# A two-layer graph network on one core: the order of work in the first two iterations

## The chip, the cores and the metric

The kernel runs on one NeuronCore of a Trainium2 chip. The core has five engines with instruction streams of their own, which meet only in semaphores: TensorE (matrix products and transposes, results to PSUM), VectorE, ScalarE, GpSimd, and SyncE (SP), which here only issues transfers. Each engine takes its instructions in the order in which they are written, so one that waits holds all behind it. The metric is the device time of one execution in microseconds (us), lower is better.

## The reference, cut to what matters

The input x is 64 batches of 128 tokens with 128 features. Two residual layers follow: multi-head attention under a mask, and a graph convolution with four small LSTMs.

```python
h = relu(layernorm(x));  x = x + attention(h, W_qkv, adj)      # 4 heads of 32, masked by adj == 0
h = relu(layernorm(x))
h = relu(adj @ (h @ Wg0 + bg0));  h = relu(adj @ (h @ Wg1 + bg1))
for p in 1..4:                   # windows of p tokens; weights Wih[p-1], Whh[p-1], both 512 x 128
    h[last token of each window] = last state of an LSTM over the window
x = x + h
```

Everything is float32. The LSTMs need the weights of all p transposed, and before them comes the graph part, which needs the attention's output.

## The kernel before, in words

The 64 batches form 16 groups of 4 (512 columns, one PSUM bank). A pipeline over the groups (`pipeline`, `Step`) does attention and graph layers: iteration k projects group k to q, k and v, puts its scores into PSUM banks 0 to 3 (`psS`), applies softmax and attention to group k-1, runs the graph layers of group k-2 and the first LSTM of group k-3, and transposes the normalized group k+1. Iterations 0 and 1 (`s.prep`) are filling iterations with code of their own, `fill(s)` on TensorE and on ScalarE; all later ones share `iteration(s)`. After the pipeline come the LSTM steps (`walk`), most of the run.

The order on each engine is written out by hand, and the order in the text is the order of execution. What matters around the change:

- **Normalization of a group g.** VectorE takes the moments (`moments(0, g, ...)`: bn_stats at L1059, bn_aggr at L1064, both x4), GpSimd computes rstd (`rsqrt`, L510 and L512), and then X is normalized into `xn`: groups 0 and 1 on VectorE (`normalize`, L1070), groups from 2 on by GpSimd (`first_norm`, L520). TensorE transposes `xn` (`transposed`, L739, into `psB` or `psK`), ScalarE reads the result twice (`read_hT`, L613 to `hT`, L614 to `hT_hi`), and VectorE makes the rest `hT_lo` from the difference (`split_hT`, L1077).
- **Projections.** `value(s)` (L936) needs `hT`; `project` (L761, q and k) needs `hT_hi` and `hT_lo`.
- **Weights.** There are eight, numbered m: 0 to 3 are Wih of the four p, 4 to 7 Whh. They are staged by two transfers of 1 MB into the last part of X (`wst`), because that part is not yet in use; the loads of x's last groups wait until all are transposed. Each takes four transposes on TensorE (`transpose_weight`, L739), one read by ScalarE to W_hi (`read_weight`, L563) and one difference by VectorE to W_lo (`split_weight`, L1083). Their banks (`psW`) are, for 0 to 3, the banks 0 to 3 of the scores; for 4 to 7 the banks 6, 4, 7 and 6 again.
- **Masks and scores.** `put_mask` (L848) opens the banks of the scores, and in the filling iterations waits for `w_lo_done`, the count of weights split, since the banks were theirs; `scores()` (L843) follow. Then VectorE takes row maxima and differences (`shift`, L1133 and L1135), ScalarE exp (L568), TensorE transposes the probabilities by halves (`transpose_prob`, L739), ScalarE reads them (`read_probT`, L563), and TensorE multiplies with v (`attend`, L830).
- **The start of each stream.** SP issues x's group 0, adj, waits for group 0, then Wih, group 1, Whh, six rows of biases and the other groups, each when the one before has landed. TensorE transposes adj and the biases, group 0, makes row sums of adj (L904), and then transposes weights 0 and 1 once Wih has landed; weights 2 and 3 come in `fill` between group 0's projections and group 1's transposes. ScalarE reads the weights at the matching places. VectorE, behind the preparation of W_qkv's low part, takes the moments of group 1 before `split_hT(1, 0)`, splits weights 0 and 1, normalizes group 1, splits weights 2 and 3, prepares the biases, and enters the pipeline, whose iteration 0 begins with the moments of group 2.

Of the kernel before, what the change touches and what calls it, by code (L numbers as in the profile page):

```python
# [16 lines left out]
MAX_SKIP = 4  # L17


def gnn_block(  # L20
# [177 lines left out]
    with ExitStack() as ctx:  # L198
# [106 lines left out]
        psX = {True: psK, False: psB}  # L305
# [8 lines left out]
        x_loaded = sem("x_loaded")  # L314
# [141 lines left out]
        @block.sync  # L456
        def _(sp):
            def load(g):
                sp.dma_start(X[:, ds(g * GB, GB), :],
                             x[ds(g * GB, GB), :, :].rearrange("b n d -> n b d")).then_inc(x_loaded, 16)  # L460


            load(0)
            sp.dma_start(adj_sb[:], adj).then_inc(w_loaded, 16)
            sp.wait_ge(x_loaded, 16)
            sp.dma_start(wst[0], Wih.rearrange("p (c j) i -> j (p c) i", j=P)).then_inc(wih_loaded, 16)
            load(1)
            sp.dma_start(wst[1], Whh.rearrange("p (c j) i -> j (p c) i", j=P)).then_inc(whh_loaded, 16)
            sp.wait_ge(bg_zeroed, 1)
            for row in range(0, ROWS, PART):  # L470
                sp.dma_start(bg_rows[row:row + 1, 0, :], bg0.rearrange("(a n) -> a n", a=1)).then_inc(bg_loaded, 16)
                sp.dma_start(bg_rows[row:row + 1, 1, :], bg1.rearrange("(a n) -> a n", a=1)).then_inc(bg_loaded, 16)
            with sp.Fori(2, EARLY) as g:
                sp.wait_ge(x_loaded, g * 16)
                load(g)
            sp.wait_ge(wT_done, 2 * MAX_SKIP)
            with sp.Fori(EARLY, GROUPS) as g:
                sp.wait_ge(x_loaded, g * 16)
                load(g)

            def store(g):
                sp.dma_start(out[ds(g * GB, GB), :, :].rearrange("b n d -> n b d"),
                             X[:, ds(g * GB, GB), :]).then_inc(out_stored, 16)

            with sp.Fori(0, GROUPS - OUT_GROUPS) as g:
                sp.wait_ge(out_ready, g + 1)
                store(g)
            for g in range(GROUPS - OUT_GROUPS, GROUPS, 2):
                sp.wait_ge(out_ready, g + 1)
                store(g)  # L490
            sp.wait_ge(out_stored, 16 * GROUPS)
# [60 lines left out]
        def _(act):  # L552
# [8 lines left out]
            def read(to, psum, done, count, ready, func=ACT.Copy):  # L561
                act.wait_ge(done, count)
                a_.activation(to, psum, func).then_inc(ready, 1)  # L563
# [47 lines left out]
            def read_hT(psum, count, par):  # L611
                act.wait_ge(xnT_done, count)
                a_.activation(hT, psum, ACT.Relu).then_inc(hT_ready, 1)  # L613
                a_.activation(hT_hi[:, par, :], psum, ACT.Relu).then_inc(hT_hi_ready, 1)  # L614

            def read_weight(m):

                read(W_hi[:, m // MAX_SKIP, m % MAX_SKIP, :], psW(m), wT_done, m + 1, w_hi_done)
# [1 line left out]
            act.wait_ge(w_loaded, 16 * 5)  # L620
            a_.activation(wqk_hi[:], wqk_raw, ACT.Copy).then_inc(wqk_hi_ready, 1)
            read_hT(psB, 1, 0)
            read_weight(0)
            read_weight(1)

            def last_iteration(k):

# [24 lines left out]
            def fill(s):  # L652

                k = s.k
                read_v(s)
                read(qT[:], psQ, q_done, k + 1, q_ready)
                read(kT[:], psK, k_done, k + 1, k_ready)
                if not s.mid:
                    read_weight(2)
                    read_weight(3)  # L660
                read_hT(psX[s.back], k + 2, 1 - s.par)
                if s.mid:
                    exp(s, 0)
                    for m in s.weights:
                        if m == s.weights[3]:
                            read_probT(s, 0)
                        read_weight(m)
                    exp(s, 1)
                    read_probT(s, 1)
# [64 lines left out]
        def _(pe):  # L734
# [173 lines left out]
                transposed(psW(m), w).then_inc(wT_done, 1)  # L908


            pe.wait_ge(wih_loaded, 16)
            transpose_weight(0)
            transpose_weight(1)

            def last_iteration(s):

                k = s.k
# [21 lines left out]
            def fill(s):  # L939

                k = s.k
                value(s)
                pe.wait_ge(hT_lo_ready, k + 1)
                if not s.mid:
                    pe.wait_ge(wqk_ready, 1)
                interleave([], project(s, psQ, 0, q_done))
                interleave([], project(s, psK, D, k_done))
                if not s.mid:
                    transpose_weight(2)
                    pe.wait_ge(sums_ready, 1)  # L950
                    transpose_weight(3)

                pe.wait_ge(xn_ready, k + 2)
                transposed(psX[s.back], xn).then_inc(xnT_done, 1)
                if s.mid:

                    pe.wait_ge(whh_loaded, 16)
                    pe.wait_ge(q_ready, k + 1)
                    pe.wait_ge(v_ready, k + 1)
                    for m in s.weights:  # L960
                        if m == s.weights[2]:
                            pe.wait_ge(hT_hi_ready, k + 2)
                        if m == s.weights[3]:
                            transpose_prob(s, 0)
                            pe.wait_ge(w_lo_done, m - 2)
                        transpose_weight(m)
                    pe.wait_ge(q_ready, k + 1)
                    pe.wait_ge(w_lo_done, 2 * MAX_SKIP - 2)
                    interleave([], attend(s, 0))
                    transpose_prob(s, 1)  # L970
                else:
                    pe.wait_ge(w_lo_done, 2)
                put_mask((0, 1))
                if s.mid:
                    pe.wait_ge(probT_ready, k * 2)
                    pe.wait_ge(k_ready, k + 1)
                    interleave(attend(s, 1), [lambda h=h: put_mask((h,)) for h in (2, 3)])
                else:
                    pe.wait_ge(w_lo_done, MAX_SKIP)
                    put_mask((2, 3))  # L980
                pe.wait_ge(k_ready, k + 1)
                scores()
# [71 lines left out]
        def _(dve):  # L1054
# [25 lines left out]
            def split_weight(m):  # L1080
# [13 lines left out]
            v_.tensor_copy(bias_2[:], ps[:, 2, P:P + 2 * C]).then_inc(prep_done, 1)  # L1094
            dve.wait_ge(wqk_hi_ready, 1)
            v_.tensor_tensor(wqk_lo[:], wqk_raw, wqk_hi[:].bitcast(F32), ALU.subtract).then_inc(wqk_ready, 1)
            dve.wait_ge(x_loaded, 32)
            moments(0, 1, stats1, var1)
            split_hT(1, 0)

            dve.wait_ge(sums_done, 1)
# [2 lines left out]
            mid, end = slice(PART, 2 * PART), slice(2 * PART, ROWS)  # L1104
            v_.tensor_tensor(sums_parts[mid, :], ps[mid, 3, 0:N], sums_parts[mid, :].bitcast(F32), ALU.subtract)\
                .then_inc(sums_ready, 1)
            split_weight(0)
            split_weight(1)
            dve.wait_ge(xnT_done, 1)
            normalize(0, 1, xn, rstd1, xn_ready)  # L1110
            split_weight(2)
            split_weight(3)
            v_.tensor_tensor(bias[:], bias_2[:, 0:C], bias_2[:, C:2 * C], ALU.add).then_inc(bias_ready, 1)
            dve.wait_ge(bias_ready, 1)
            v_.tensor_scalar(half_bias[:], bias[:, 0:GATES], 0.5, None, ALU.mult)
# [237 lines left out]
```

## Time and profile before

| | |
|---|---|
| median of 3 runs | 537.26 us (537.23 to 538.68) |
| the profiled execution's own time | 531.79 us |
| its span, first to last instruction | 530.0 us |
| TensorE busy | 496.4 us (94%) |
| VectorE busy | 409.3 us (77%) |
| ScalarE busy | 343.1 us (65%) |
| GpSimd busy | 150.1 us (28%) |

The profile is of one execution. A span starts at the first instruction, and all positions below are microseconds from there. Busy shares are averages over stages with different limits, so a share says little on what a change in one stage is worth. For that the chain of waits is read: it follows the work that ended last back, at each step to what released it.

### The profile page before, as it was taken

The page shows a single profiled execution, that of the slowest core. Times are in us where ns is not written, and L with a number is a line of the kernel's source. Part 1 is how long each engine was busy: PE and PEld are TensorE (multiplying, and loading weights), DVE is VectorE, ACT ScalarE, POOL GpSimd, SP SyncE. Part 2 cuts the span into 40 slices and gives each one's busy share as a digit, 9 for nine tenths or more (in the row PEclk, how much of TensorE's full clock was granted, in tenths as well). Part 3 has the DMA queues.
Part 4 walks back from the last instruction along what each step waited for, and adds up shares of the span by engine and source line. Part 5 has one row for each costly group of instructions (what it writes and reads, how often), then busy time and mean ns, then how long its engine had stood idle before and what let it go on. Part 6 is the DMA issues. An engine that isn't in the chain of part 4 may idle for free.

```text
span 530.0 us, 9995 instructions
## 1 busy us (share of the span) xinstructions
PE 496.4 (94%) x3464; PEld 429.9 (81%) x3464; DVE 409.3 (77%) x929; ACT 343.1 (65%) x561; POOL 150.1 (28%) x167
## 2 busy tenths in 40 slices
PE   3787999999999999999998899999999999999994
PEld 2577888888888888888888787888999987888884
DVE  3856887788777977788665678888888879986875
ACT  2456766686667766686656776777776757665551
POOL 2434325442545335442101012111222122222211
PEclk9999999999999999999998999999999999999998
DMA  7332000000000000000000000000000000000225
GB/s 213 98 99 80 22 2 1 2 0 0 0 0 0 0 0 0 0 0 0 2 1 1 1 1 0 2 0 1 1 1 1 0 2 0 1 0 1 80 80 158
DMA packets 18778, 11.29 MB, mean 21 GB/s; under 512 B 662, under 2 KB 17724, under 8 KB 18748
## 3 DMA queue, kind: packets, MB, share of 16 engines
q1 hardware_dynamic: 17052, 10.03, 6.7%
q10 hardware_dynamic: 1696, 0.87, 0.6%
q8 instruction: 17, 0.28, 0.2%
q14 instruction: 13, 0.11, 0.1%
HBM read 6.70 MB, written 4.19 MB: 21 GB/s over the span
## 4 chain that ended last, share of the span: by engine, by line
PE 71%; DVE 14%; ACT 7%; issue 4%; DMA 2%; POOL 1%; DVEq 0%; ACTq 0%; SPq 0%; POOLq 0%
PE ps L894 25%; PE ps L830 10%; PE ps L739 7%; PE ps L750 6%; DVE S_hi L1208 3%; PE ps L843 3%; PE ps L771 3%; PE ps L787 3%; PE ps L848 2%; PE ps L936 2%; DVE arena L1195 2%; PE ps L761 2%; PE ps L804 2%; PE ps L802 2%; PE ps L803 2%
## 5 line engine op out<-in xcount | busy, mean ns | idle before, releaser
L599 ACT ACTIVATE arena<-ps,bias 128x512 f32<-128x512 f32 (+1 forms) x207 | 121.2, 625 | 45.4 <-PE ps L894 43.6
L563 ACT ACTIVATE arena<-ps 128x512 f32<-128x512 f32 (+1 forms) x112 | 77.6, 720 | 49.0 <-PE ps L750 42.3
L543 POOL TENSOR_TENSOR arena<-arena 128x512 f32<-128x512 f32 (+1 forms) x36 | 43.5, 1208 | 179.6 <-ACT arena L599 179.6
L894 PE MATMUL ps<-H_hi,W_hi 128*128 128x512 f32 (+2 forms) x207 | 75.6, 365 | 3.3 <-DVE S_lo L1210 2.2
L894 PE MATMUL ps<-H_lo,W_hi 128*128 128x512 f32 (+2 forms) x207 | 74.8, 362 | 0.0
L894 PE MATMUL ps<-H_hi,W_lo 128*128 128x512 f32 (+2 forms) x207 | 74.8, 361 | 0.0
L830 PEld LDWEIGHTS ps<-arena 128*128 128x128 f32 x512 | 64.1, 191 | 12.7 <-issue 8.5
L830 PE MATMUL ps<-arena 128*128 128x33 f32 x512 | 63.5, 269 | 3.6 <-ACT arena L563 2.0
L510 POOL TENSOR_TENSOR veps<-mv,eps 128x4 f32<-128x4 f32 x32 | 11.7, 365 | 183.9 <-DVE mv L1064 183.9
L520 POOL TENSOR_SCALAR arena<-X,mv,rstd 128x128 f32<-128x128 f32 x56 | 59.4, 1071 | 1.5
L739 PE MATMUL ps<-ident,arena 128*128 128x128 f32 x384 | 50.3, 279 | 7.7 <-POOL arena L520 2.7
L1195 DVE TENSOR_TENSOR arena<-arena 128x512 f32<-128x512 f32 (+1 forms) x53 | 34.0, 642 | 23.8 <-ACT arena L585 23.8
L894 PE MATMUL ps<-S_lo,W_hi 128*128 128x512 f32 (+1 forms) x144 | 51.9, 360 | 0.0
L894 PE MATMUL ps<-S_hi,W_lo 128*128 128x512 f32 (+1 forms) x144 | 51.9, 360 | 0.0
L894 PE MATMUL ps<-S_hi,W_hi 128*128 128x512 f32 (+1 forms) x144 | 51.8, 360 | 0.0
L739 PEld LDWEIGHTS ps<-ident,arena 128*128 128x128 f32 x384 | 44.4, 155 | 9.1 <-POOL arena L520 3.2
L585 ACT ACTIVATE arena<-arena 128x512 f32<-128x512 f32 (+1 forms) x57 | 32.3, 567 | 26.6 <-DVE arena L1188 26.3
L894 PEld LDWEIGHTS ps<-H_hi,W_hi 128*128 128x128 f32 x207 | 39.0, 188 | 10.4 <-DVE S_lo L1210 3.0
L894 PEld LDWEIGHTS ps<-H_hi,W_lo 128*128 128x128 f32 x207 | 39.0, 188 | 5.3
L894 PEld LDWEIGHTS ps<-H_lo,W_hi 128*128 128x128 f32 x207 | 39.0, 188 | 4.9
L1135 DVE TENSOR_TENSOR arena<-ps,rmax 128x1024 f32<-128x1024 f32 x32 | 39.2, 1224 | 1.1
L750 PEld LDWEIGHTS ps<-adjT,arena 128*128 128x128 f32 x256 | 31.9, 195 | 9.4 <-ACT arena L563 7.6
(105 smaller groups left out, 981.6 us busy)
## 6 DMA issues: line engine op xcount, KB each, us to landing
X<-in_x_dram SPq DMA_DIRECT2D x16, 256.0 KB, 2.8
out_dram<-X SPq DMA_DIRECT2D x14, 256.0 KB, 2.4
out_dram<-X ACTq DMA_DIRECT2D x2, 256.0 KB, 3.9
arena<-in_L_gnn_W_dram ACTq DMA_DIRECT2D x1, 128.0 KB, 3.1
wg<-in_L_gnn_Wg_dram ACTq DMA_DIRECT2D x2, 64.0 KB, 2.3
bg_rows<-in_L_gnn_bg_dram SPq DMA_DIRECT2D x6, 0.5 KB
wv<-in_L_gnn_W_dram ACTq DMA_DIRECT2D x1, 64.0 KB, 3.1
adj_sb<-in_adj_dram SPq DMA_DIRECT2D x1, 64.0 KB, 3.3
```

Source lines behind the costliest of these rows:

```text
L520: l = g_.tensor_scalar(xn[:, b, :], X[:, ds(g * GB + b, 1), :].rearrange("p a d -> p (a d)"), mv[:, 0, b, 0:1], rstd[:, 0, b:b + 1], ALU.s ...
L543: g_.tensor_tensor(ig[:, it.buf, 0:w], sig_i[:, it.buf, 0:w], tanh_g[:, it.buf, 0:w], ALU.mult)\
L563: a_.activation(to, psum, func).then_inc(ready, 1)
L585: a_.activation(tanh_c[:, it.buf, 0:width(it.p)], slot(cell, it), ACT.Tanh).then_inc(tanhs, 1)
L599: a_.activation(to[:, it.buf, 0:w], ps[:, 4 * it.par + j, 0:w], func, bias=bias[:, col:col + 1])\
L739: last = nc.tensor.transpose(to[:, b * P:(b + 1) * P], src[:, b, :], ident[:])
L750: l = mm(to[:, b, :], h[:, b * D:(b + 1) * D], adjT[:], start=True, stop=True)
L771: l = mm(psA[:, b * D:(b + 1) * D], u1T[:, b * N:(b + 1) * N], wg[:, 0, :], start=False, stop=b == GB - 1)
L830: l = mm(psO[:, half, o * (HD + 1):(o + 1) * (HD + 1)], probT[:, h, b * N:(b + 1) * N], v_sb[:, 1 - s.par, b, h, :], start=True, stop=True)
L894: l = mm(o, wt, v, start=m == 0, stop=m == len(terms) - 1)
L1135: v_.tensor_tensor(prob.rearrange("p (c n) -> p c n", n=N)[:, part, :], s3[:, part, :], rmax[:, part].unsqueeze(2).to_broadcast([P, 2 * GB ...
L1195: v_.tensor_tensor(h_f[:, it.buf, 0:w], sig_o[:, it.buf, 0:w], tanh_c[:, it.buf, 0:w], ALU.mult)\
```

## The change

Four streams are reordered; no instruction is added or taken away. On SP, x's group 1 is issued ahead of Wih. On VectorE, `split_hT(1, 0)` and the adj sums go ahead of group 1's moments, group 1's normalization ahead of all weight splits, and weights 0 to 3 are split together behind it. On TensorE, weights 0 to 3 all stand in iteration 0 behind group 0's projections and group 1's transposes; in iteration 1, weights 4 and 5 stand ahead of group 2's transposes, and 6 and 7 behind them as before. ScalarE's reads follow TensorE's order.

```diff
 # SP
             sp.wait_ge(x_loaded, 16)
+            load(1)
             sp.dma_start(wst[0], Wih...).then_inc(wih_loaded, 16)
-            load(1)
             sp.dma_start(wst[1], Whh...).then_inc(whh_loaded, 16)
 # ScalarE
             read_hT(psB, 1, 0)
-            read_weight(0)
-            read_weight(1)
 # ScalarE, fill
                 read(kT[:], psK, k_done, k + 1, k_ready)
+                if s.mid:
+                    for m in s.weights[:2]:
+                        read_weight(m)
+                read_hT(psX[s.back], k + 2, 1 - s.par)
                 if not s.mid:
-                    read_weight(2)
-                    read_weight(3)
-                read_hT(psX[s.back], k + 2, 1 - s.par)
+                    for m in s.weights:
+                        read_weight(m)
                 if s.mid:
                     exp(s, 0)
-                    for m in s.weights:
+                    for m in s.weights[2:]:
                         if m == s.weights[3]:
                             read_probT(s, 0)
                         read_weight(m)
 # TensorE
-            pe.wait_ge(wih_loaded, 16)
-            transpose_weight(0)
-            transpose_weight(1)
 # TensorE, fill
                 interleave([], project(s, psK, D, k_done))
-                if not s.mid:
-                    transpose_weight(2)
-                    pe.wait_ge(sums_ready, 1)
-                    transpose_weight(3)
+                if s.mid:
+                    pe.wait_ge(whh_loaded, 16)
+                    pe.wait_ge(v_ready, k + 1)
+                    pe.wait_ge(q_ready, k + 1)
+                    for m in s.weights[:2]:
+                        transpose_weight(m)
                 pe.wait_ge(xn_ready, k + 2)
                 transposed(psX[s.back], xn).then_inc(xnT_done, 1)
-                if s.mid:
-                    pe.wait_ge(whh_loaded, 16)
-                    pe.wait_ge(q_ready, k + 1)
-                    pe.wait_ge(v_ready, k + 1)
+                if not s.mid:
+                    pe.wait_ge(wih_loaded, 16)
                     for m in s.weights:
+                        if m == s.weights[3]:
+                            pe.wait_ge(sums_ready, 1)
+                        transpose_weight(m)
+                if s.mid:
+                    for m in s.weights[2:]:
                         if m == s.weights[2]:
                             pe.wait_ge(hT_hi_ready, k + 2)
 # VectorE
-            dve.wait_ge(x_loaded, 32)
-            moments(0, 1, stats1, var1)
             split_hT(1, 0)
...
-            split_weight(0)
-            split_weight(1)
+            dve.wait_ge(x_loaded, 32)
+            moments(0, 1, stats1, var1)
             dve.wait_ge(xnT_done, 1)
             normalize(0, 1, xn, rstd1, xn_ready)
-            split_weight(2)
-            split_weight(3)
+            for m in range(MAX_SKIP):
+                split_weight(m)
```

## Rows read from the trace of the kernel before

**Rows 1.** The page: busy time and share; TensorE's busy tenths in 40 slices.
```profile
PE 496.4 (94%) x3464; PEld 429.9 (81%) x3464; DVE 409.3 (77%) x929; ACT 343.1 (65%) x561; POOL 150.1 (28%) x167
...
PE   3787999999999999999998899999999999999994
```

**Rows 2.** The chain of waits, 0 to 60 us: start, duration, what.
```profile
0.73 3.44 DMA X<-in_x_dram
...
4.25 6.58 DMA X<-in_L_gnn_Wih_dram
...
10.87 1.97 PE ps L739 x8
...
17.06 1.29 DVE W_lo L1083 x2
...
19.31 0.87 DVE stats L1059 x4
...
22.43 3.15 POOL arena L520 x4
...
25.62 0.67 PE ps L739 x4
...
27.40 0.95 ACT arena L568
...
28.86 1.90 DVE W_lo L1083 x3
...
30.87 1.94 PE ps L830 x16
```

**Rows 3.** The timeline, 0 to 30 us: start, duration, engine, line, operation.
```profile
5.16 1.56 SPq L459 DMA_DIRECT2D X<-in_x_dram  x1
...
8.08 1.11 PE L739 MATMUL ps<-ident,arena 128*128 128x128 f32 x4 [2.26 <-DVE arena L1070]
...
9.72 0.59 ACT L614 ACTIVATE S_hi<-ps 128x512 fp32r<-128x512 f32 x1
...
11.76 0.87 DVE L1059 BATCH_NORM_STATS2 stats<-X 128x6 f32<-128x128 f32 x4 [2.97 <-DMA X<-in_x_dram]
...
12.63 1.87 PE L936 MATMUL ps<-wv,arena 128*128 128x128 f32 x8
...
12.96 0.66 DVE L1077 TENSOR_TENSOR S_lo<-arena,S_hi 128x512 fp32r<-128x512 f32 x1
...
13.54 0.28 DVE L1102 CAST sums_parts<-ps 96x128 fp32r<-96x128 f32 x1
13.76 1.01 POOL L512 TENSOR_TENSOR rstd<-veps,minus_half 128x4 f32<-128x4 f32 x1
13.85 0.28 DVE L1105 TENSOR_TENSOR sums_parts<-ps,sums_parts 32x128 fp32r<-32x128 f32 x1
...
14.17 1.29 DVE L1083 TENSOR_TENSOR W_lo<-ps,W_hi 128x512 fp32r<-128x512 f32 x2
...
15.37 1.10 DVE L1070 TENSOR_SCALAR arena<-X,mv,rstd 128x128 f32<-128x128 f32 x4
...
15.75 1.03 PE L739 MATMUL ps<-ident,X 128*128 128x128 f32 x8
...
16.62 0.60 PE L739 MATMUL ps<-ident,arena 128*128 128x128 f32 x4
...
20.05 1.16 PE L936 MATMUL ps<-wv,arena 128*128 128x128 f32 x8
```

**Rows 4.** The timeline where exp meets the weights' reads.
```profile
28.23 1.57 ACT L563 ACTIVATE W_hi<-ps 128x512 fp32r<-128x512 f32 x3
...
28.40 1.09 PE L739 MATMUL ps<-ident,arena 128*128 128x128 f32 x8 [0.29 <-ACT arena L568]
...
29.66 1.06 ACT L563 ACTIVATE arena<-ps 128x1024 f32<-128x1024 f32 x1
```

**Rows 5.** Windows: busy by engine, granted clock (PEclk), DMA share.
```profile
23.00:25.50 2.50, 0.00 (x0) 0.00 (x0) 2.47 (x3) 0.54 (x1) 2.50 (x4) 1.00 0.35 105
```

More of the change, by code:

```diff
@@ L947, in fill @@
                 interleave([], project(s, psK, D, k_done))
-                if not s.mid:
-                    transpose_weight(2)
-                    pe.wait_ge(sums_ready, 1)
-                    transpose_weight(3)
+                if s.mid:
[4 more added lines that the diff above has]
+                        transpose_weight(m)
                 pe.wait_ge(xn_ready, k + 2)
                 transposed(psX[s.back], xn).then_inc(xnT_done, 1)
+                if not s.mid:
+                    pe.wait_ge(wih_loaded, 16)
+                    for m in s.weights:
+                        if m == s.weights[3]:
+                            pe.wait_ge(sums_ready, 1)
+                        transpose_weight(m)
                 if s.mid:
-                    pe.wait_ge(whh_loaded, 16)
-                    pe.wait_ge(q_ready, k + 1)
-                    pe.wait_ge(v_ready, k + 1)
-                    for m in s.weights:
+                    for m in s.weights[2:]:
                         if m == s.weights[2]:
```

## The prediction

> **What bounds the kernel now.** I read the page first: TensorE is busy 94% of the span, but its row of tenths opens with 3, 7, 8, 7 [rows 1]. Over most of the span TensorE is the bound and no waiting is left to win; the change touches the first two iterations, about 31 us, where it still idles. Only that stretch needs working out, and what it gains or loses there is handed on whole: once the loop runs, TensorE has no slack in which a late start could be caught up.
>
> Next the chain of waits from the start [rows 2]. It goes through Wih's transfer (landed at 10.83), the transposes of weights 0 and 1, group 0's value and projection matmuls, and the last two weights' splits on VectorE, which end at 18.35. From there it stays on VectorE: biases and bg_parts, then the moments of group 2 at 19.31. Then GpSimd's rsqrt and its slow normalization (3.15 us), group 2's transposes at 25.62, ScalarE's reads of them, exp of the first half of the scores to 28.34, and the attention matmuls of the first half (line 830) at 30.87. So the question is not when TensorE gets to the weights, but when VectorE has split weight 3 and comes to the moments of group 2: from 18.35 on one serial chain leads to 30.87.
>
> Last the timeline of the first 30 us, engine by engine [rows 3], for durations and for what each engine has queued.
>
> **The transfers.** x1 is now issued in Wih's place, at 4.25 (it was issued at 5.16 and landed, by the start of its moments, at 11.7) [rows 2, 3]. Bounds for its landing: the 3.4 us that x0 took from issue gives 7.7; Wih's own 6.6 us gives 10.8. I take 7.7, its position now being first. It makes no difference: VectorE first wants it at 11.5 (below). Wih goes behind it; the two together ended at 11.7 before, so Wih lands by about 11.7. It was needed at 10.87 and is now needed at 16.4: 4.7 us of cover. Whh and the loads behind it stay where they are in SP's queue: the bias rows' loads and load(2) come behind the same number of bytes as before, so group 2 is there when its moments start, now later.
>
> **Group 1's chain to its transposes.** All durations are taken start to start from [rows 3]. hT_hi of group 0 ends at 10.31, and VectorE used to be stuck then, waiting for x1 ahead of the hT split. Now it splits at 10.33; split to sums copy takes 0.58, to the subtraction 0.31, and 0.32 more to the next instruction: the moments of group 1 start at 11.54. From their start to the end of rstd it was 11.76 to 14.77, or 3.01: now 14.55. VectorE is idle and waiting, so it normalizes at 14.58 and ends at 15.68 (1.10), where before two weight splits held it and the normalization ran from 15.37 to 16.47. TensorE transposes group 1 at 15.74, in place of 16.62: **0.88 earlier**. That is the gain.
>
> **What it costs.** All four weights of Wih now come behind that. At the faster rate the four transposes of group 1 take 0.66 [rows 2], to 16.40, and a weight each 0.5 (eight in 1.03, [rows 3]), so the transposes stay ahead of ScalarE. ScalarE: the two reads of hT take 1.09 (26.31 to 27.40), 16.42 to 17.51; the first weight read ends 0.50 later at 18.01, the rest follow at 0.5 [rows 4]. VectorE splits from 18.03. Two splits take 1.29, three 1.90 [rows 2], so each further one 0.61 and four 2.51: the last ends at **20.54, against 18.35, 2.19 later**. Before, two of the four had been split at 14.17, in time in which VectorE was waiting for rstd, and only two came behind group 1's transposes; two splits more (1.22) and the reads of hT (1.09), which now precede the weights' reads on ScalarE, outweigh the 0.88. The masks and scores of group 0 wait for these splits and shift likewise.
>
> **Everything to exp shifts by the same 2.19.** The moments of group 2 stand behind the splits in VectorE's order: 19.31 becomes 21.50; the normalization on GpSimd ends at 27.8, group 2's transposes run at 27.8, exp of the first half ends at 30.53. Group 0's score maxima and differences wait for its scores and shift by the same; they lay on VectorE beside GpSimd's normalization and still do. Nothing in this stretch waits on a transfer, so nothing absorbs.
>
> **Step 1 gives a little back.** Weights 4 and 5 now run between the projections and group 2's transposes, where TensorE was empty (23.00 to 25.50, no matmul, [rows 5]) and ScalarE nearly so. With the shift the projections end near 25.2, the two weights take 1.0, and their reads end near 27.0, before the transposes at 27.8: hidden, cost zero. What leaves the chain is two weight reads between exp and the read of probT. But these reads (28.34 to 29.80) mostly lay beside the eight probT transposes of the first half, which run 28.40 to 29.49 [rows 4] whatever ScalarE does. From the end of exp to the attention matmuls it was 2.53; now 0.05 to the transposes, 1.09 for them, 0.02, 1.06 for ScalarE's read [rows 4], 0.13 to the matmuls: 2.35. The gain is **0.18**. Bounds: nothing, if the split of weight 5 rather than this read ends that wait, to 1.0, both reads taken out in full. I take 0.18, since it comes from rows in series. Behind 30.87 VectorE, ScalarE and TensorE keep their order, and weight 7's read and split follow probT's read as before.
>
> Sum: +2.19 - 0.18 = **+2.0 us**. The profiled execution took 531.79 around a span of 530.0; it would take 533.8. The timed runs have a median of 537.26, 5.5 above the profiled one; the shift in the start is a matter of durations that the same engines have in both, so I add it: **539.3 us**, 0.37% slower. What can be told from no change here is 0.3%, or 1.6 us.
>
> **TensorE's rate in the start.** The granted clock stands at 1.00 throughout [rows 5], but the same transposes take 1.11 for four at 8.08 and 0.60 for four at 16.62, and the value matmuls 1.87 for eight at 12.63 against 1.16 for eight at 20.05 [rows 3]. So I read the matmuls until about 14.2 as at the lower of the two levels (1.2 GHz), whatever the column says. After the change TensorE runs the value matmuls from 9.85 to about 11.7, the projections from there to 13.1 (14.3 if all still slow), then nothing until 15.74. Before, it ran unbroken from 10.87. The empty stretch of 2.7 us before 25.62 was followed by four transposes in 0.67 [rows 2], so a pause of 1.4 to 2.6 is likely survived. If it isn't: four transposes in 1.11, and weights at 0.98 each (eight in 1.97, [rows 2]) end at 20.8 instead of being hidden behind ScalarE's reads; weight 3 is split at 22.1: 1.6 more.
> By the Trainium skill (TensorE: Matmul & The Clock Gate, "Part 1: The HAM clock gate") the slow clock is the default and activity releases it; by this rule moving work away from ahead of the pause can only make the release less sure, and gives that 1.6. That the early durations are long agrees with it; no row shows a pause as early as this one.
>
> **Rivals.**
> 1. The slow rate persists, or returns, at 15.74: +2.0 + 1.6 = +3.6, 540.9. For: early durations, the new pause. Against: the 2.7 us pause that did no harm. 0.12.
> 2. More is given back in step 1: ScalarE turns out to be what bounds it and both reads count whole (1.0), with perhaps the maxima and moments overlapping better: +2.19 - 1.0 = +1.2, 538.5. For: on the chain ScalarE and VectorE W_hi/W_lo pieces stand there. Against: the probT transposes can't start before exp ends. 0.22, and this, with what lies a few tenths to either side of zero, is the case of "same".
> 3. The other side, faster: the chain from 19.31 on is governed by group 1's arrival and not by the splits. Then 0.88 is won in step 0, and 1.0 in step 1: -1.9, 535.4. It decides at the moments of group 2: faster if they start before about 19.0. For: group 1 is no doubt ready earlier, and TensorE's first work no longer waits 1.3 us for Wih. Against: in VectorE's order four splits stand ahead of these moments, and the scores' banks are the weights' banks, so no mask can go in before. 0.08.
> The forecast itself, +1.6 to +2.6: 0.58.
>
> **How the numbers follow.** Slower by over 0.3% (above 538.87): the forecast, rival 1, and a small part of rival 2, 0.70; from this I take 0.02 for a forecast that is a few tenths too high, which leaves 0.68. Same: rival 2 and that rest, 0.24. Faster: 0.08. The forecast lies only 0.4 us above the bound, so a mis-sized term of half a microsecond alone turns "slower" into "same". Range: down to 537.4, where rival 2 gives back all its pieces and the shift is nearly gone; up to 541.0, which holds rival 1: 537.4 to 541.0.
>
> **What would show it right or wrong.** In the changed profile: x1 landed before 11; VectorE's hT split at 10.3 and the moments of group 1 at 11.5; group 1's transposes at 15.7; the last of four splits at 20.5; the moments of group 2 at 21.5; first attention matmuls at 32.9 (30.87 before); weights 4 and 5 transposed before group 2 without anything waiting for them. The transposes at 15.7 lasting 0.6 or 1.1 decides rival 1. It is wrong if the moments of group 2 start at or before 19.3, if the matmuls at line 830 start before 31.5, or if two microseconds lost there are found again later, for instance as a shorter iteration 2 or 3.

## The result and the profile after

The changed kernel is slower: 540.18 us median of 22 runs, against 535.09 for 22 runs of the kernel before beside it. The ratio is 1.0073, with a 95% interval of 1.0045 to 1.0100, or 3.9 us (2.4 to 5.4). The times lie in groups (below), so a median can jump from one group to the next: the medians are 5.1 us apart, the means 3.6 (539.24 and 535.63). The forecast was +2.0 us. The changed kernel's profiled execution took 536.52 around a span of 534.7, 4.7 more than that of before.

The times do not scatter evenly, and the mean granted clock of each execution sorts them: the changed kernel's are 534.86 at 0.993, 535.9 to 536.9 at 0.986 to 0.989, and 541.2 to 542.7 at 0.970 to 0.977, with two in between (538.67 and 539.22). Ratios and clock counts in this document leave out executions over 1.5% above the fastest of their kernel, five in the experiments' table (564.56, 561.5 and 617.77 at mean clocks of 0.848, 0.846 and 0.753, and two near 541.1), while medians are over all. So two profiles must be compared position by position, and the clock must be looked at beside the chain.

The chain of waits of the changed kernel (start, duration, what); in between, from 21.40 on, it has the same links as before:

```profile
19.18 2.22 DMA X<-in_x_dram
21.40 0.86 DVE stats L1061 x4
...
24.50 3.15 POOL arena L520 x4
27.69 0.67 PE ps L740 x4
...
29.47 0.95 ACT arena L568
...
32.77 1.94 PE ps L831 x16
...
36.98 1.04 PE ps L831 x4
...
49.12 1.94 PE ps L831 x16
```

Against [rows 2] the moments of group 2 are 2.09 later (21.40 for 19.31), group 2's transposes 2.07 (27.69 for 25.62), the first attention matmuls 1.90 (32.77 for 30.87). The view names a transfer of x as what released the moments at 21.40, but group 2 had landed before: its load is the one issued at 12.56 and landed at 15.89, and in an experiment below its moments start at 16.08. The moments come 0.98 behind the last split here and 0.96 before (18.35 to 19.31), so VectorE's own order decides them. The same matmuls of the next group, further down the chain of the kernel before:

```profile
34.92 0.60 PE ps L830 x4
...
44.23 1.94 PE ps L830 x16
```

They are 2.06 later at 36.98, and 4.89 later at 49.12 (44.23 before). Between these two positions 2.8 us were lost in work that the change doesn't touch. The four matmuls at 36.98 take 1.04 instead of 0.60. Windows of the changed kernel, busy time by engine (PE, PEld, DVE, ACT, POOL), then the granted clock (1.00 is 2.4 GHz, 0.50 is 1.2), DMA share and GB/s:

```profile
34.00:36.00 2.00, 2.00 (x17) 1.66 (x16) 1.89 (x13) 0.25 (x2) 0.81 (x2) 0.83 0.22 66
36.00:45.00 9.00, 8.65 (x58) 7.29 (x57) 3.47 (x7) 0.83 (x1) 3.56 (x5) 0.50 0.30 88
45.00:46.00 1.00, 1.00 (x7) 0.88 (x6) 1.00 (x4) 0.29 (x1) 0.00 (x0) 0.72 0.77 229
```

The same stretch of the kernel before:

```profile
36.00:45.00 9.00, 6.32 (x73) 5.61 (x72) 7.64 (x19) 3.98 (x6) 3.00 (x5) 1.00 0.32 93
```

From about 35.3 to 45.5 TensorE was granted 0.50, 1.2 in place of 2.4 GHz, and its 8.65 us busy carried 58 matmuls where 6.32 had carried 73. The busy time misleads: busier, with less done. The profiled execution of before is not free of low stretches either: its clock is 0.50 for 3.4 us between 283 and 288. That cost it 0.2 us (its attention matmuls there are 8.32 apart, 281.27 and 289.59, against 8.13 in the changed kernel). Behind 60 us the distance of the two stays nearly what it was at 49.12: 4.90 at 265 (269.93 for 265.03) and 4.7 at the end.

The timeline of the changed kernel, for the steps of iteration 0:

```profile
9.99 2.07 PE L933 MATMUL ps<-wv,arena 128*128 128x128 f32 x8 [0.26 <-ACT arena L613]
10.46 0.69 DVE L1079 TENSOR_TENSOR S_lo<-arena,S_hi 128x512 fp32r<-128x512 f32 x1 [1.56 <-ACT S_hi L614]
...
11.69 0.87 DVE L1061 BATCH_NORM_STATS2 stats<-X 128x6 f32<-128x128 f32 x4
...
14.47 1.11 DVE L1072 TENSOR_SCALAR arena<-X,mv,rstd 128x128 f32<-128x128 f32 x4 [1.49 <-POOL rstd L512]
...
15.64 0.66 PE L740 MATMUL ps<-ident,arena 128*128 128x128 f32 x4 [1.02 <-DVE arena L1072]
...
16.13 1.91 PE L740 MATMUL ps<-ident,X 128*128 128x128 f32 x16
...
17.30 2.08 ACT L563 ACTIVATE W_hi<-ps 128x512 fp32r<-128x512 f32 x4
17.94 2.48 DVE L1085 TENSOR_TENSOR W_lo<-ps,W_hi 128x512 fp32r<-128x512 f32 x4 [2.36 <-ACT W_hi L563]
...
25.05 1.06 PE L740 MATMUL ps<-ident,X 128*128 128x128 f32 x8
```

Group 1's moments wait for no transfer, its transposes start 0.98 earlier (15.64 for 16.62), and then VectorE, idle for 2.36, starts four splits in a row that end at 20.42 (18.35 before). Weights 4 and 5 run at 25.05 in the empty stretch.

### The profile page after: what moved, and what is told of

It is laid out like the page before. It is cut to its first block, busy times and chain, and to the rows that moved or that the text cites. A ratio compares the mean times of both kernels' runs of the same rounds, so it can differ in the third digit from the quotient of the medians.

```text
span 534.7 us, 9995 instructions
## 1 busy us (share of the span) xinstructions
PE 500.7 (94%) x3464; PEld 432.1 (81%) x3464; DVE 409.5 (77%) x929; ACT 343.2 (64%) x561; POOL 149.8 (28%) x167
## 3 DMA queue, kind: packets, MB, share of 16 engines
HBM read 6.70 MB, written 4.19 MB: 20 GB/s over the span
## 4 chain that ended last, share of the span: by engine, by line
PE 70%; DVE 13%; ACT 7%; issue 4%; DMA 2%; SPq 1%; POOL 1%; DVEq 0%; ACTq 0%; POOLq 0%
PE ps L895 25%; PE ps L831 10%; PE ps L740 7%; PE ps L751 6%; PE ps L844 3%; DVE S_hi L1208 3%; PE ps L772 3%; PE ps L788 3%; PE ps L849 2%; DVE arena L1195 2%; DMA X<-in_x_dram 2%; PE ps L933 2%; PE ps L762 2%; PE ps L805 2%; PE ps L803 2%
## 5 line engine op out<-in xcount | busy, mean ns | idle before, releaser
L831 PEld LDWEIGHTS ps<-arena 128*128 128x128 f32 x512 | 65.9, 196 | 13.0 <-issue 8.7
L831 PE MATMUL ps<-arena 128*128 128x33 f32 x512 | 65.0, 273 | 3.3 <-ACT arena L563 2.4
L568 ACT ACTIVATE arena<-arena 128x1024 f32<-128x1024 f32 x32 | 33.6, 1049 | 11.6 <-DVE arena L1135 10.9
L1133 DVE TENSOR_REDUCE rmax<-ps 128x8 f32<-128x1024 f32 x32 | 39.0, 1218 | 1.4 <-PE ps L844 0.9
```

The source lines that it names most:

```text
L568: a_.activation(part, part, ACT.Exp, scale=SCALE).then_inc(exp_ready, 1)
L831: l = mm(psO[:, half, o * (HD + 1):(o + 1) * (HD + 1)], probT[:, h, b * N:(b + 1) * N], v_sb[:, 1 - s.par, b, h, :], start=True, stop=True)
L1133: v_.tensor_reduce(rmax[:, part], s3[:, part, :], AX_X, ALU.max).then_inc(max_ready, 1)
```

## The experiments

Theory: the chain is 1.9 to 2.1 longer because all four weights stand behind group 1's transposes, and on top TensorE, supplied in smaller pieces with more pauses, is granted 1.2 GHz for ten microseconds or more in more of the executions. (From 10.87 to the first attention matmuls TensorE waits five times, 4.7 us in all, before; from 9.99 seven times, 6.7 us, in the changed kernel. Its longest pause there is 1.57, against 2.72 before, so the pauses are more, not longer.) Each variant ran in 12 executions; variants measured together share a chip and the executions of the kernel before, of which there are three sets. "Clock" is the mean granted clock of an execution.

| kernel | median, us | ratio to before | clock 0.985 or lower / 0.990 or higher |
|---|---|---|---|
| before, three sets | 533.98 to 534.17 | 1 | 35 / 52 of 98 |
| changed | 540.18 | 1.0073 (1.0045 to 1.0100) | 13 / 1 of 22 |
| changed, again | 541.32 | 1.0106 (1.0067 to 1.0144) | 9 / 0 of 12 |
| changed, iteration 0's part only | 540.96 | 1.0090 (1.0054 to 1.0125) | 9 / 2 of 11 |
| before, with iteration 1's part | 535.39 | 1.0025 (0.9992 to 1.0058) | 4 / 4 of 11 |
| before, x1 and its moments first | 535.57 | 1.0025 (0.9990 to 1.0060) | 6 / 4 of 12 |
| changed, early moments | 536.95 | 1.0024 (0.9993 to 1.0055) | 6 / 1 of 12 |
| changed, weights in the pause | 536.69 | 1.0029 (0.9989 to 1.0070) | 5 / 4 of 11 |
| changed, extra transposes | 535.25 | 1.0002 (0.9970 to 1.0033) | 0 / 10 of 12 |
| before, extra transposes | 532.97 | 0.9953 (0.9920 to 0.9987) | 0 / 12 of 12 |
| before, early moments | 532.67 | 0.9941 (0.9903 to 0.9979) | 3 / 3 of 10 |
| before, early moments, iteration 1's part | 534.44 | 0.9976 (0.9938 to 1.0013) | 6 / 2 of 12 |
| before, early moments, extra transposes | 530.55 | 0.9920 (0.9887 to 0.9954) | 0 / 8 of 12 |

### Each part of the change alone

Iteration 0's part: the changed kernel, with iteration 1 as it was.

```diff
-                if s.mid:                                # TensorE, and ScalarE's reads alike
-                    ... wait whh_loaded, v_ready, q_ready
-                    for m in s.weights[:2]: transpose_weight(m)
                 pe.wait_ge(xn_ready, k + 2)
...
+                    ... the same three waits
-                    for m in s.weights[2:]:
+                    for m in s.weights:
```

> The changed kernel without its part in iteration 1: weights 4 and 5 stand behind group 2's transposes again. Path theory (the chain's own durations): step 0 costs 2.1 to 2.2 and step 1 gives back 0.2, so the first attention matmuls start at 33.0 (30.87 before, 32.77 changed) and the fastest run is 0.2 above the fastest of the changed kernel, 535.1. Rival (step 1's edit is where TensorE's clock is lost, since it spreads the transposes thin): the matmuls start at 33.0 just the same, but the clock stays at 1.00 from 30 to 60 and the median lies near 535.5, well below the changed kernel's 540.

The first attention matmuls came at 34.18 in its profile, not 33.0, as that execution already had a low stretch there. Its timeline has one more thing to see:

```profile
15.54 0.97 PE L737 MATMUL ps<-ident,arena 128*128 128x128 f32 x4 [1.96 <-DVE arena L1065]
16.30 3.31 PE L737 MATMUL ps<-ident,X 128*128 128x128 f32 x16
...
21.98 0.87 DVE L1054 BATCH_NORM_STATS2 stats<-X 128x6 f32<-128x128 f32 x4
```

The code up to here is the changed kernel's, yet the four transposes take 0.97 and the sixteen of the weights 3.31, where they took 0.66 and 1.91: behind the new pause of 1.96 most of them ran at the lower rate (granted clock 0.50 from 16 to 18), and group 2's moments came 0.6 later still. That is the forecast's first rival, in one execution, at 0.6 instead of 1.6. The median is 540.96, so this part alone is enough for a loss of the whole change's size; the rival expected about 535.5 and falls. The fastest execution, 534.31, is 0.55 below the changed kernel's fastest and not 0.2 above it, as expected: a comparison of single executions is too coarse for 0.2.

Iteration 1's part alone, on the kernel before:

```diff
+                if s.mid:
+                    ... wait whh_loaded, v_ready, q_ready
+                    for m in s.weights[:2]: transpose_weight(m)
                 pe.wait_ge(xn_ready, k + 2)
...
-                    ... the same three waits
-                    for m in s.weights:
+                    for m in s.weights[2:]:
```

> The kernel before with only the part in iteration 1. Path theory: first attention matmuls at 30.7, 0.2 earlier than before, time within 0.3% of before, unless the clock falls. Rival (clock lost by iteration 1's order): the granted clock falls to 0.50 somewhere between 30 and 46 in this run too, and the median is 1 to 4 us above before.

Its chain:

```profile
25.93 0.67 PE ps L742 x4
...
28.70 1.61 PE ps L742 x8
...
31.50 3.59 PE ps L833 x16
```

The transposes behind exp already run at the lower rate (1.61 for 1.11), so that 30.7 can't be read off: the low stretch began near 29 in this execution and lasted to 47. Both signs of the rival are there, the fall of the clock and a median 1.4 us above before. But the kernel before falls too, in 35 of 98 executions against 4 of 11 here, and the ratio doesn't tell this kernel from before: its interval holds no change and a loss of up to 3 us. So a small share of this part in the clock's loss is not excluded, and the 0.18 stays too small to be shown by itself.

### x1 first, weights left in place

```diff
             sp.wait_ge(x_loaded, 16)
+            load(1)
             ... Wih
-            load(1)
 # VectorE
-            wait x_loaded 32; moments(0, 1)
             split_hT(1, 0)
             ... sums
+            wait x_loaded 32; moments(0, 1)
             split_weight(0)
             split_weight(1)
```

> The kernel before with group 1 issued ahead of Wih, group 0's hT split ahead of group 1's moments, and these ahead of the splits of weights 0 and 1; weights 0 to 3 stay where they were on TensorE and ScalarE. Path theory: the harm is in the weights' place behind group 1's transposes, not in the transfers' order; group 1's transposes start 0.5 to 0.9 earlier, at 15.7 to 16.1, the last split ends near 17.6 (18.35 before), the first attention matmuls at 30.0 to 30.5: 0.4 to 0.9 faster, a clock loss apart. Rival (Wih behind x1 delays the weights by what x1's transfer takes): last split at 19 or later, slower than before.

The expectation was wrong and its rival right: this edit is no gain (1.0025, 0.9990 to 1.0060), and the last split ends at 20.19. Its chain:

```profile
4.78 6.74 DMA X<-in_L_gnn_Wih_dram
...
11.56 1.97 PE ps L739 x8
13.53 1.71 PE ps L936 x8
15.24 2.52 PE ps L761 x6
...
18.90 1.29 DVE W_lo L1083 x2
```

Wih lands 0.7 later (weights transposed at 11.56, 10.87 before), and in the kernel before Wih is on the chain: the projections and the last splits follow 0.7 later, and 1.1 more because the projections ran at the lower rate here (2.52 for the six; 1.42 in the profile of before, from 14.50). Group 1's transposes come behind all that on TensorE, at 18.45, so the early moments bring them nothing. The expectation had cost the transfers' exchange at nothing, which holds only where the weights come late, as in the changed kernel.

### Is it the clock?

The changed kernel once more, unchanged:

> The changed kernel once more, beside its variants on the same chip. Clock theory: its executions fall again into groups by their mean granted clock, near 535 to 537 at 0.986 to 0.993 and near 541 to 542 at 0.970 to 0.977, with a ratio to before of 1.005 to 1.010; the profile's low stretch may lie elsewhere than at 35 to 45 (it is at another place in each execution), while every position up to the first low stretch repeats within 0.2. Rival: the low stretch belongs to a place in the program and comes back at 35.

Windows of this execution:

```profile
26.00:28.00 2.00, 0.44 (x5) 0.22 (x3) 1.97 (x2) 0.91 (x2) 1.73 (x3) 1.00 0.48 134
28.00:30.00 2.00, 0.82 (x6) 0.59 (x5) 1.33 (x3) 1.52 (x3) 0.00 (x0) 0.78 0.02 5
30.00:32.00 2.00, 2.00 (x11) 1.77 (x10) 0.60 (x1) 1.10 (x2) 0.00 (x0) 0.50 0.46 131
32.00:34.00 2.00, 1.29 (x10) 1.08 (x8) 0.09 (x1) 1.43 (x3) 0.00 (x0) 0.87 0.00 0
36.00:38.00 2.00, 1.94 (x8) 0.97 (x6) 1.53 (x4) 0.88 (x1) 1.74 (x3) 0.50 0.20 59
38.00:46.00 8.00, 7.71 (x54) 6.97 (x55) 2.51 (x5) 0.15 (x1) 2.61 (x4) 0.50 0.29 84
```

Same program, other places: group 1's transposes at 15.75 and group 2's at 27.79 repeat the first profile within 0.11, but the clock first falls near 29, after two microseconds with 0.44 us of matmuls, comes back near 32.5, and falls again near 36 and near 53. The first attention matmuls stand at 33.73 instead of 32.77. The executions fall into two groups again: three at 535.99 to 536.71 with mean clocks of 0.986 to 0.989, nine at 540.69 to 542.66 with 0.970 to 0.980. The rival, a fixed place, falls.

Then TensorE was kept supplied: transposes of adj whose result is overwritten or never read, where TensorE waits in iterations 0 to 2. They change nothing in the output.

```diff
+            def filler(to, n):
+                for m in range(n):
+                    nc.tensor.transpose(to[:, 0:P], adj_sb[:], ident[:])
...
+                if s.mid:
+                    filler(psB, 12)
+                else:
+                    pe.wait_ge(q_ready, 1)
+                    filler(psQ, 7)
                 pe.wait_ge(xn_ready, k + 2)
                 transposed(psX[s.back], xn).then_inc(xnT_done, 1)
... (and 8, 9, 4, 5 and 12 at five other waits)
```

> The changed kernel with extra TensorE transposes of adj whose results are overwritten or never read, put where TensorE waits in the first three iterations (7, 12, 8, 9, 4, 5 and 12 of them, at 0.13 us each); the rest is unchanged, the output too. Clock theory (1.9 of the loss is the longer chain, the rest is that TensorE, with more empty stretches in iterations 0 and 1, is granted 1.2 GHz for ten or more microseconds in more of the executions): the mean clock rises to 0.99 in most runs and the median falls from 540 to about 535 to 536. Rival (the low clock comes from something else, so that filling gives nothing): mean clocks of 0.970 to 0.977 in half of the runs and a median of 540 to 541 as before.

> The kernel before with the same kind of extra transposes in its own waits (4, 5, 18, 4, 5 and 12). Clock theory: the runs near 537 to 539 (mean clock 0.979 to 0.985) go away and the median falls to about 533; the difference between this and the changed kernel with extra transposes is the chain's 1.9 to 2.2 us alone. Rival: the same spread as before, 533 to 539, and a difference of 4 us or more.

The median of the changed kernel goes from 540.2 and 541.3 to 535.25, and no execution is at 0.985 or lower. Timeline of the changed kernel with extra transposes:

```profile
32.81 1.94 PE L831 MATMUL ps<-arena 128*128 128x33 f32 x16 [0.33 <-ACT arena L563]
...
46.17 1.94 PE L831 MATMUL ps<-arena 128*128 128x33 f32 x16 [0.77 <-ACT arena L563]
```

and of the kernel before with them:

```profile
30.18 1.94 PE L830 MATMUL ps<-arena 128*128 128x33 f32 x16 [0.16 <-DVE W_lo L1100]
...
43.54 1.94 PE L830 MATMUL ps<-arena 128*128 128x33 f32 x16 [0.77 <-ACT arena L563]
```

The first position, 32.81, is that of the plain changed kernel (32.77): filling doesn't shorten its chain. The second is 46.17 instead of 49.12, 2.95 less: that is what the low stretch of 10.2 us cost. This one execution did not keep it: its clock is at 0.50 for 3.4 us from about 48 and again from about 270, which cost 1.55 (16.92 from 46.17 to the next such matmuls, 15.37 in the plain changed kernel) and 1.44, and so it took 536.60, no less than the plain one's 536.52. The gain shows in the median of 12, not in this pair, and what a microsecond at the lower clock costs depends on the place: 0.29 us at 35 to 46, 0.46 at 48, 0.06 at 283 in the kernel before.

Between the two filled kernels the distance is 2.63 at either position and 2.28 in the medians. It is the chain's part with fillers in both. It is 2.63 and not 1.90, since in the kernel before the fillers also bring the full rate earlier: its projections run at it from 13.56, and its first attention matmuls come 0.69 before the plain kernel's.

### What in the chain costs it

On the changed kernel, the moments of group 2 ahead of the splits; the last two lines take them out of iteration 0, where they stood:

```diff
             normalize(0, 1, xn, rstd1, xn_ready)
+            dve.wait_ge(x_loaded, 48)
+            dve.wait_ge(xn_ready, 2)
+            moments(0, 2, stats1, var1)
             for m in range(MAX_SKIP):
                 split_weight(m)
...
-                if s.next2:
+                if s.next2 and s.at > 0:
```

> The changed kernel with one more edit on VectorE: the moments of group 2 stand ahead of the splits of weights 0 to 3, in the 2.4 us in which VectorE waits for ScalarE's first weight read. If the chain after the splits goes through the moments of group 2, as forecast, group 2's transposes no longer wait for GpSimd: they start near 25.6 in place of 27.69, exp starts near 26 to 27 in place of 29.5, and the first attention matmuls start 2 to 3.5 us earlier, at 29.3 to 30.8; the time falls by as much. Rival (the scores' chain, and not group 2's, ends last there): it moves by less than 1.

Its timeline:

```profile
16.08 0.88 DVE L1061 BATCH_NORM_STATS2 stats<-X 128x6 f32<-128x128 f32 x4 [0.51 <-DMA X<-in_x_dram]
...
21.01 1.81 PE L844 MATMUL ps<-arena 32*128 32x128 f32 x32
22.75 2.08 PE L933 MATMUL ps<-wv,arena 128*128 128x128 f32 x8
...
27.25 0.60 PE L740 MATMUL ps<-ident,arena 128*128 128x128 f32 x4
...
32.37 1.94 PE L831 MATMUL ps<-arena 128*128 128x33 f32 x16 [0.77 <-ACT arena L563]
```

Group 2 is ready early now, but in this execution scores and value ran at the lower rate (1.81 and 2.08 for 1.17 and 1.16; granted clock 0.50 from 22 to 24), and only 0.4 was won by 32.37. The times say more: the median is 536.95, the ratio to before falls from 1.0073 and 1.0106 to 1.0024, the fastest run from 534.86 to 532.19. The expected 25.6 for the transposes was too early; 0.4 in this profile against some 2.6 to 4.4 in the ratios leaves the exact share of chain and clock open.

Weights 0 and 1 into TensorE's pause, ahead of group 1's transposes (ScalarE's reads alike, weights 2 and 3 behind as before this edit); VectorE as changed:

```diff
+                if not s.mid:
+                    pe.wait_ge(wih_loaded, 16)
+                    for m in s.weights[:2]: transpose_weight(m)
                 pe.wait_ge(xn_ready, k + 2)
                 transposed(psX[s.back], xn).then_inc(xnT_done, 1)
```

> The changed kernel with weights 0 and 1 transposed (and read by ScalarE) behind the projections, ahead of group 1's transposes, in TensorE's pause of 14.6 to 15.6; VectorE's order is left as changed. If the 2.19 came from all four weights standing behind group 1's transposes, two reads (1.0) and two splits (1.2) leave the chain: the last split ends at 19.2 to 19.4 in place of 20.42, the moments of group 2 start at 20.3 in place of 21.39, the first attention matmuls at 31.6 to 31.8 where the clock is full: 1.0 to 1.2 faster than the changed kernel, and still 0.8 slower than before. Rival (the transposes of group 1, at the earliest moment, are worth more than the weights): no gain or a loss, as group 1's transposes start later.

Its timeline:

```profile
13.22 1.04 PE L739 MATMUL ps<-ident,X 128*128 128x128 f32 x8
15.63 0.66 PE L739 MATMUL ps<-ident,arena 128*128 128x128 f32 x4 [1.37 <-DVE arena L1074]
...
17.93 1.29 DVE L1087 TENSOR_TENSOR W_lo<-ps,W_hi 128x512 fp32r<-128x512 f32 x2 [1.03 <-ACT W_hi L563]
...
20.18 0.87 DVE L1063 BATCH_NORM_STATS2 stats<-X 128x6 f32<-128x128 f32 x4
...
26.49 0.66 PE L739 MATMUL ps<-ident,arena 128*128 128x128 f32 x4 [1.59 <-POOL arena L520]
```

Group 1's transposes are not held up (15.63), the last split ends at 19.22 (20.42), the moments of group 2 start at 20.18 (21.39), group 2's transposes at 26.49 (27.69): 1.2 earlier at each, as expected. It is the two splits alone: the last splits start at 17.93 as in the changed kernel (17.94), so the two weights' reads had lain beside the splits and cost nothing. The attention matmuls, at 32.44 behind a low stretch, don't show it. The median is 4.6 below the changed kernel's beside it (536.69 and 541.32), more than the 1.2; by the counts (5 of 11 low against 9 of 12) the rest may be the clock, which this run doesn't separate.

### A version that beats both

The early moments on the kernel before, without and with iteration 1's part:

> The kernel before with one edit on VectorE: the moments of group 2 go directly behind group 1's normalization, ahead of the splits of weights 2 and 3. On the changed kernel this brought group 2's transposes to 27.25 and the fastest run down by 2.7. Here: group 2's transposes start near 23 (25.62 before), exp near 25.5 (27.4), the first attention matmuls at 29 to 29.5 (30.87): 1.3 to 1.9 faster where the clock is the same. Rival (the splits, now 1.2 later, carry masks and scores and eat it): first attention matmuls at 30.5 or later, no gain.

> The same with the change's part in iteration 1 too (weights 4 and 5 ahead of group 2's transposes). With group 2 ready early, weights 4 and 5 no longer run in an empty stretch but stand ahead of its transposes: these start at 24.5 and exp waits for ScalarE's two weight reads. Expected: within 0.5 of the kernel with the early moments alone. Rival (the two reads are what bounds iteration 1): 0.5 to 1 faster still.

The first is 0.6% faster than before. Its timeline:

```profile
16.84 0.87 DVE L1059 BATCH_NORM_STATS2 stats<-X 128x6 f32<-128x128 f32 x4
...
23.63 0.60 PE L739 MATMUL ps<-ident,arena 128*128 128x128 f32 x4
...
28.87 2.27 PE L830 MATMUL ps<-arena 128*128 128x33 f32 x16 [0.59 <-DVE W_lo L1083]
```

2.0 earlier at the attention matmuls, a little more than expected. With iteration 1's part these come at 29.48, 0.6 later: the reads of weights 4 and 5 now stand ahead of group 2's on ScalarE, in a stretch that is no longer empty. The median is 1.8 higher, where within 0.5 was expected, but the intervals of the two overlap.

With the extra transposes too (4, 5, 3, 4, 5 and 12 of them):

> Both things that helped, on the kernel before: the moments of group 2 ahead of the splits of weights 2 and 3, and extra transposes in TensorE's waits (4, 5, 3, 4, 5 and 12). If they are independent: first attention matmuls at 28.3 to 28.6, mean clock 0.99 or more, median 530 to 531.5, 0.7 to 0.9% faster than before. Rival (the early moments take away the long wait, so that little is left for the extra transposes to hold): 532 to 533, as the early moments alone.

```profile
28.48 1.94 PE ps L830 x16
...
41.84 1.94 PE ps L830 x16
```

Its chain stands 2.4 ahead of before at both positions (30.87 and 44.23), and the median is 530.55, 0.8% below before (0.9920, 0.9887 to 0.9954). No execution is at 0.985 or lower. The interval overlaps that of the early moments alone (0.9903 to 0.9979), so that the extra transposes add to them is seen in the clocks and positions and not yet in the ratio.

## Why the prediction was right, and where it fell short

- **Where it is decided, and the sign: right.** The distance of the two profiles is 4.9 at 49 us and 4.9 at 265: it arises in the first three iterations. That it was handed on whole came out as forecast.
- **Group 1's gain: right.** Forecast 15.74 for the transposes, measured 15.64; moments forecast at 11.54, measured at 11.69.
- **The transfers: right for this kernel.** Neither x1 nor Wih is waited for. In the kernel before the same exchange costs 0.7, as the kernel with x1 first showed; the later place of the weights hides it.
- **The splits' 2.19: right, but not its composition in words.** Measured 2.07 (20.42), and 2.09 at group 2's moments. The forecast also explained it as two splits (1.22) and two reads of hT (1.09) against the 0.88 gained, which makes 1.43 and not 2.19. In the kernel before the last two splits did not wait for group 1's transposes at all: weights 2 and 3 were transposed ahead of these (15.75 and 16.62, [rows 3]). The pieces that do add up are the last splits' later start, behind group 1's transposes and the reads of hT (17.94 for 17.06, 0.88), and two splits more (2.48 for 1.29, 1.19). Taking two weights out again gave the 1.2 back.
- **Step 1's 0.18: as forecast by position** (2.07 at group 2's transposes, 1.90 at the attention matmuls: 0.17), though not separable in times.
- **"+2.0" as the sum: too small, by the clock.** The step that failed is that on TensorE's rate, which looked for a loss at 15.74 alone, gave it 1.6 and a chance of 0.12, and put nothing for it into the sum. Its place was wrong: that pause was survived in both profiles of the changed kernel (four transposes in 0.66 behind 1.02 and behind 2.17), though not in the one of iteration 0's part alone, while the clock fell at 29 or 35, at times twice. Its size was wrong: 2.95 for one stretch of 10.2 us. And its question was wrong: it asked whether the clock falls, when it falls in the kernel before as well, in 35 of 98 executions to a mean of 0.985 or lower, against 22 of 34 of the changed. The runs with extra transposes give the clock's share: with them the two kernels' medians are 2.3 us apart, without them the ratios say 3.9 and 5.7 (1.0106), so 1.6 to 3.4 are the clock's. An estimate from the mean clocks agrees: 0.9876 over the executions of before, 0.9789 over the changed, so (0.9876 - 0.9789) x 2 x 535 = 9.3 us more at 1.2 GHz per execution (at half the clock, a stretch lowers the mean by half its share); at 2.95 for 10.2 it is worth 2.7, and with the chain's 1.9 that makes 4.6. It is rough, as the price of a low stretch depends on its place.

  The page cited in the prediction (the Trainium skill, TensorE: Matmul & The Clock Gate) says further, under "HAM oscillation — how this bites in real kernels", that a kernel which makes TensorE wait between short bursts falls back to the slow clock and pays for coming back each time. The windows at 26 to 34 of the repeated run agree in kind, 1.26 us of matmuls in four microseconds and then a fall near 29, though the waits there are shorter (the longest 1.56) than the waits for transfers described there. The forecast had used that page of the Trainium skill for the rise of the clock only.
- **Rivals.** The first was right in kind, wrong in place and size; that its +3.6 lies near the measured 3.9 is chance. The second (more given back in step 1) and the third (group 1's arrival governs) are out by position: group 2's moments moved with the splits to 21.4. The third would have needed what the early moments do. The 0.70 for slower is the forecast and the first rival alone (0.58 and 0.12); the small part of the second that it was said to hold was not counted.
- **The median.** The forecast added its shift to 537.26, the median of three runs; over 22 runs the kernel before has 535.09. That 540.18 lies inside 537.4 to 541.0 is therefore partly luck: from 535.09 the same forecast gives 537.1 and the same range 535.2 to 538.8, and the term too small and the base too high nearly cancel. The 5.5 us between its profiled execution and that median were left unexplained. Most of them were probably the clock: later executions of this kernel average 533.5 at 0.992 and 538.3 at 0.979. The clue to the missing term stood in the times.

What stays open: when exactly the clock falls in a given execution, whether iteration 1's part has a share in its falling more often, and how much of the early moments' gain on the changed kernel is chain.

## What to carry to other kernels

Moving work "later, where it is needed" costs nothing only if the engines behind it have room there: two splits that had filled VectorE's wait for rstd came to stand, behind ScalarE's two reads of hT, in the one serial chain. Where an in-order engine waits, look for the start of the next long chain (here group 2's moments) and see whether it fits into the wait. And read the spread of the times against each execution's mean clock before adding a forecast to a median: here, with many short waits, a longer chain cost its own length and then the clock.

## What the runs showed of the hardware

- The granted clock took 1.00 and 0.50 in stretches of its own, at places that differ from one execution of the same program to the next (35.3 to 45.5; 29 to 32.5, 36 to 46 and 53 to 57), and a stretch that began after thinner work (4.19 us busy in the 8 before 34) lasted on through 8.65 us busy of 9.
- 57 extra transposes of about 0.13 us each, put where TensorE waits, brought the changed kernel from 540 to 541 down to 535.25: work without use, on the bounding engine, made the kernel faster. On the kernel before 48 of them gave 0.5%. In these 24 executions the mean clock was never under 0.988.
- A stretch at 0.50 had no fixed price: 10.2 us of it cost 2.95 us of the chain, 3.4 us cost 1.55 at 48, 1.44 at 270 and 0.2 at 283.
- The granted clock's column reads 1.00 in the first microseconds although durations there are at the lower rate (value's eight matmuls 2.07 at 9.99, 1.16 at 22.12 in the changed kernel): until the first fall, durations and not the column tell the rate.
